# One of six dequantization steps moved from VectorE to ScalarE in a transformer layer on eight cores

## The edit

The third operation of each unit, `d3 = 2*d2 - 1` on 128x1024 bf16, is computed by ScalarE as an activation with scale 2 and a bias tile of -1, in place of a VectorE `tensor_scalar`. Its place in the program, its operands and its buffers stay. `p1`, the last VectorE operation of the unit, reads `d3`.

```diff
@@ -377,9 +377,10 @@
                 P.op("dve", lambda e: e.tensor_scalar(
                     d2[:, 0:n], d1[:, 0:n], 0x3F00, None, ALU.add), rd=[b1], wr=[b2])
-                P.op("dve", lambda e: e.tensor_scalar(
-                    d3[:, 0:n], d2[:, 0:n].bitcast(BF16), 2.0, 1.0,
-                    ALU.mult, ALU.subtract), rd=[b2], wr=[b3])
+                P.op("act", lambda e: e.activation(
+                    d3[:, 0:n], d2[:, 0:n].bitcast(BF16), AF.Identity,
+                    scale=2.0, bias=cs["negone"][:, 0:1]),
+                    rd=[b2, cB["negone"]], wr=[b3])
```

## The program it belongs to

```python
_FP4_LUT = [0.0, 0.5, 1.0, 1.5, 2.0, 3.0, 4.0, 6.0, -0.0, -0.5, ..., -6.0]
nib = w[:, :, None] >> shifts & 15
vals = _FP4_LUT[nib].reshape(out_f, in_p * 8)
w_dense = vals * s_full                       # [2*5632, 2048] and [2048, 5632]
...
xn = _layernorm(x)                            # x: (8, 4096, 2048)
# attention: 16 heads of 128, K and V from latents of 64, rope, causal softmax
# feed-forward: silu(gate) * up, down projection, RMS norm
x = x + attn(xn) @ proj_w + ffn(xn)
```

## Baseline

| | before |
|---|---|
| time, median of 3 runs | 10958.12 us |
| all runs | 10958.12, 10999.55, 10151.24 us |
| profiled execution | 10154.34 us; span of its slowest core 10152.8 us |
| cores of the profiled execution | 10083.5 to 10152.8 us |
| PE, DVE (VectorE), ACT (ScalarE), POOL (GpSimd) busy | 75%, 26%, 26%, 15% |

### Its profile

One profiled execution on the slowest core, in us unless ns is written; L12 is line 12 of the kernel. 1 busy time (PEld: TensorE's weight loads), 2 busy tenths in 40 slices (PEclk: granted clock), 3 DMA queues, 4 the chain that ended last, 5 costly groups with the idle time before them and its releaser, 6 DMA issues.

```text
span 10152.8 us, 97533 instructions; the slowest of 8 cores (10083.5 to 10152.8 us)
## 1 busy us (share of the span) xinstructions
PE 7642.1 (75%) x29821; PEld 2826.9 (28%) x30408; DVE 2677.6 (26%) x4704; ACT 2634.6 (26%) x4179; POOL 1495.6 (15%) x1104
## 2 busy tenths in 40 slices
PE   3445544777778888888888888888488768988885
PEld 1112211222222222222222222222233323433332
DVE  6888884443421011110111111110100100011121
ACT  1111110334334444444444444444000000000000
POOL 5677764333310000000000000000000000000000
PEclk8777767888889989999989999889799888999996
DMA  7445444322221222111121112121333333334332
GB/s 200 146 141 153 150 138 122 70 66 61 72 60 40 50 53 50 45 40 42 41 66 45 44 38 50 45 56 37 122 100 102 107 113 124 121 111 142 132 124 82
DMA packets 1097022, 888.44 MB, mean 88 GB/s; under 512 B 866259, under 2 KB 995284, under 8 KB 1072596
## 3 DMA queue, kind: packets, MB, share of 16 engines
q1 hardware_dynamic: 955092, 570.68, 20.7%
q10 hardware_dynamic: 104128, 196.11, 6.2%
q0 software_dynamic: 37312, 115.38, 3.9%
HBM read 640.79 MB, written 241.17 MB: 87 GB/s over the span
## 4 chain that ended last, share of the span: by engine, by line
PE 59%; DVE 16%; issue 8%; ACT 6%; DMA 6%; SPq 2%; POOL 1%; DVEq 1%; ACTq 0%; POOLq 0%
PE yd L1048 12%; PE gp L685 11%; PE up L685 10%; PE smp L830 6%; PE yps L832 5%; PE ap L906 5%; PE sp L801 4%; ACT pt L819 3%; PE qp L593 2%; DVE f0d2b L378 2%; SPq L176 2%; DVE f0d3b L380 1%; DMA ysl<-y_s 1%; DMA ht<-h_s 1%; DMA wqb<-wqb_s 1%
## 5 line engine op out<-in xcount | busy, mean ns | idle before, releaser
L819 ACT ACTIVATE pt<-sp,nbias 128x512 bf16<-128x512 f32 x1792 | 1218.4, 687 | 1091.7 <-PE sp L801 1055.3
L1048 PE MATMUL yd<-ht,dnw 128*128 128x512 bf16 x5511 | 1269.5, 389 | 75.3 <-DMA dnw<-wdn_s 34.9
L685 PE MATMUL gp<-xfq,guw 128*128 128x512 bf16 x5499 | 1297.6, 394 | 24.9 <-DMA guw<-wgu_s 13.2
L685 PE MATMUL up<-xfq,guw 128*128 128x512 bf16 x5499 | 1237.1, 379 | 7.0
L830 PE MATMUL smp<-pt,onesb 128*1 128x512 bf16 (+3 forms) x2304 | 884.0, 384 | 365.1 <-DVE pt L810 110.8
L801 PE MATMUL sp<-qh,ktb 128*128 128x512 bf16 (+3 forms) x2224 | 852.0, 393 | 126.8 <-DVE rbcs L855 120.3
L832 PE MATMUL yps<-pt,vtb 128*128 128x512 bf16 (+3 forms) x2272 | 899.5, 396 | 0.0
L696 DVE TENSOR_TENSOR hb<-sil,up 128x1024 bf16<-128x1024 bf16 x176 | 214.9, 1221 | 2566.2 <-PE up L685 2440.3
L1048 PEld LDWEIGHTS yd<-ht,dnw 128*128 128x128 bf16 x5632 | 552.5, 100 | 766.1 <-issue 159.8
L906 PE MATMUL ap<-pwb,ysl 128*128 128x512 bf16 x2008 | 480.2, 400 | 376.3 <-DMA ysl<-y_s 294.5
L685 PEld LDWEIGHTS gp<-xfq,guw 128*128 128x128 bf16 x5632 | 562.6, 101 | 699.4 <-issue 108.6
(11 more groups left out here) (92 smaller groups left out, 5666.9 us busy)
## 6 DMA issues: line engine op xcount, KB each, us to landing
guw<-wgu_s SPq DMA_DIRECT2D x1408, 128.0 KB, 3.1
dnw<-wdn_s ACTq DMA_DIRECT2D x64, 1408.0 KB, 6.5
wqb<-wqb_s SPq DMA_DIRECT2D x112, 512.0 KB, 5.3
wgu_s<-f0wo POOLq DMA_DIRECT2D x176, 256.0 KB, 2.8
h_s<-hb SPq DMA_DIRECT2D x352, 128.0 KB, 1.8
ht<-h_s SPq DMA_DIRECT2D x8, 5632.0 KB, 26.9
xts<-x SPq DMA_DIRECT2D x32, 1024.0 KB, 8.0
xq<-x ACTq DMA_DIRECT2D x64, 512.0 KB, 6.7
```

What stands on the lines that cost most here:

```text
L685: last = e.matmul(tgt[:, m * MW:(m + 1) * MW], guw_s[op_][:, cc * 256 + col: cc * 256 + col + 128], xf_s[:, cc * TQ + m * MW: cc * TQ + (m ...
L819: P.op("act", lambda e, sp_=sp_, pp=pp: e.activation(pt_s[pp][:], sps[sp_][:], AF.Exp, bias=cs["nbias"][:, 0:1], scale=SCALE), rd=[spsB[sp ...
L1048: last = e.matmul(yds[tti][:, m * DW:(m + 1) * DW], dnw_s[ccp][:, ic * 128:(ic + 1) * 128], ht_s[tti][:, ic * TT + m * DW:(ic) * TT + (m + ...
```

## On the chip

Slower: a run takes 1.1% more time than it did.

The changed kernel is slower: it takes 1.0112 times the time of the kernel before (95% interval 1.0079 to 1.0146), some 114 us of 10152. The lowest times of the two kernels are 10239.5 and 10151.24 us.

What follows compares the result with a forecast made beforehand. In stage 1 VectorE was taken as the fullest engine, with the chain of waits through its unit operations and GpSimd's products. Terms -50, +25, +21 and +18 sum to +14 us: 10167 us, range 10090 to 10240.

Steps and rivals of the forecast that it cites:

- the gain: Units up to 2,930 us: -0.1 us for each of some 180, -0.4 us for 80 behind a product; -50 us.
- the first slab: First slab of stage 1: `p1` waits for the q block's eviction, +1.6 us, 16 times; +25 us.
- stage 2: Every second unit's store stands in ScalarE's list ahead of the next `d3`: +0.5 us 36 times, +18 us.
- a shorter way from `d2` to `p1`: In a unit, 1.4 us from `d2` to `p1` becomes some 1.25 us with `d3` on ScalarE; -0.1 us taken.
- a neighbour would stand behind the product in `d3`'s place: On VectorE, `d4`, the operation after `d3`, would wait behind GpSimd's product in its place.
- The seven further slabs: Start of each: `p1` moves from 948.90 to 953.1 us, some 3 us of the 4.2 should last; +21 us.
- The strongest way to the other side: VectorE's own time is the whole price, `d4` does not wait: 268 us go, 9885 us; faster by over 2%: 0.03.

## Looking back

### Why the prediction was wrong

The kernel unpacks packed weights in 264 units. `d3` is the third operation of a unit; the change moved it from VectorE to ScalarE. `p1`, the last VectorE operation of the unit, reads it, and GpSimd's two products follow. In stage 1, eight slabs of 512 rows, a unit stands behind each of the 16 q blocks of a slab, and ScalarE's list has the eviction of the q product ahead of that unit's `d3`. The forecast was 10167 us, 14 us above the kernel before; the changed kernel takes about 10,265 us.

The main cause of the 1.12% is order, not work: in ScalarE's list `d3` stands behind the eviction of the q block, and so VectorE's `p1`, and GpSimd behind it, wait for TensorE's q product. Putting `d3` ahead of that eviction, with nothing taken off ScalarE, brought the end of stage 1 on core 4 from 1820 us to 1696 us, and on four cores to 1694 to 1708 us (1712 to 1733 before the change); the time, of one execution, was 10121 us. Adding only that wait to the kernel before, without moving any work, moved the end of stage 1 by 79 us, where the change moves it by 98 (medians of eight cores). That the wait costs was foreseen; how much it costs in the last slab was not. Of the 98 us between the forecast and the measured time the last slab gives about 50, the gain some 25, the first slab 15 to 20 and the six slabs between them 7; stage 2 takes some 10 off.

Point by point; a cost "with the gain taken out" is that of the changed kernel beside the one with `d3` ahead of the eviction, cores 4 to 7 of both:

- The gain was put at 50 us: 0.1 us a unit from a shorter way from `d2` to `p1`, and 0.4 us for 80 operations that had run behind a GpSimd product. That a neighbour would stand behind the product in `d3`'s place was right, though it was `d5` and not `d4`: its means rose from 452 and 427 ns to 729 and 1214 ns. The shorter way was mis-sized. ScalarE's `d3` took 1.15 us, not the 1.02 us of the row that I used, which reads another memory and has no bias tile; with the handovers `p1` starts 1.40 us after the end of `d2` when nothing is ahead (168.16 - 166.76 in the kernel with `d3` first), exactly as before. What is left is the pair of units behind each normed tile: from one tile to the next it takes 17.0 us in place of 17.8, some 24 us over 32 tiles. With the order mended stage 1 ended 25 us ahead of the kernel before (medians of cores 4 to 7), and stage 2 gave 7 to 10 us back. So the gain was half of what the sum had.
- The first slab was to cost 25 us, and cost 38, or 39 to 45 with the gain taken out. The mechanism was right, the size was not: I priced the wait of `p1` at 1.6 us, from the end of the eviction in the kernel before; it was 3.2 to 4.8 us in nearly every block, because VectorE's cast of the next q weights comes after `p1` and the q product after that cast, so the product itself came later. And in this new order `d1`, the first operation of the unit, stands behind GpSimd's product, at 2.33 us in 13 of the last 14 blocks, where before it took 0.42 us in 8 of them.
- The seven further slabs were to cost 3 us each. In six of them it is 4 us each with the gain taken out, or 2 us net (202.6 us a slab against 200.6 before). That step held.
- The seventh of these is the step that failed. I took the last slab for another such slab, 3 us, and it cost 52.6 us (52 to 58 with the gain taken out). Its units are of the down weights, stored by SyncE and ScalarE in turn, and SyncE's store stands ahead of the q weight loads. I had counted the stores only in stage 2. The price of one wait was read where it is paid once; here it lies on a ring that it passes eight times (product, store, weight load, q product, eviction, `d3`, `p1`, product), with a 4.6 us weight load and a 6 us q product now added between `d3`'s inputs and GpSimd's product. With those stores moved from SyncE's list to ScalarE's this slab took 215.6 us with `d3` on ScalarE and 195.8 us with it on VectorE, so the price fell to 19.8 us. With `d3` ahead of the eviction and the stores left where they were the slab cost nothing more than before: 244 to 248 us, against 246 to 251 before the change.
- Stage 2 was to cost 18 us for stores ahead of `d3`, and cost 7 to 10. There three units come at a time, with one or two of their stores in ScalarE's list. The 12 groups that end on a unit stored by SyncE, and so have a ScalarE store just ahead of their last `d3`, reach ScalarE's `Ln` mostly 0.7 to 0.8 us later than before, counted from their first `d2`, and the other 12 mostly 0.2 us later.
- The strongest way to the other side, 268 us saved, did not come: VectorE's busy time fell by only 45.6 us in all, and 327.5 us of waiting came in.

The Trainium skill, on its page "PSUM — Partial Sum Buffer", section "Engine vs sequencer instructions", calls the queues of ScalarE, VectorE and GpSimd strict FIFO. By that rule an operation inherits every wait of what stands ahead of it, and the trace agrees: in a block of the first slab `d2` was ready at 160.21 us, the eviction ahead of `d3` waited for the q product until 162.72 us, and `d3` started at 163.20 us.

### What to carry to other kernels

Before an operation moves to a less busy engine, read that engine's list at the very place: what stands ahead of the operation, and what that waits for. The moved operation takes over that wait, and passes it to all that reads its result. Look at each stage apart, also at its last slab, for rings (chains of waits that close on themselves) through an engine that stores and loads in one list; a wait on a ring is paid at every turn. Here one exchange, of `d3` and the eviction in ScalarE's list, mended it.

### What the runs showed of the hardware

A 128x1024 activation with a bias tile, bf16 from SBUF to SBUF, took 1147 to 1152 ns in all 264 cases, where the same size out of PSUM without one (`sil`) took 1024 ns. A table change took 1283 ns; none was added for Identity, as both kernels have 291. By the Trainium skill, page "ScalarE: Activation LUTs", section "What ACT_TABLE_LOAD costs", an activation with a bias operand takes about 280 ns + 0.833 ns an element, so an estimate of 1133 ns here; the trace agrees within 20 ns.

A VectorE operation of a unit that comes while GpSimd's product is under way ends just after it: `d2`, `d3`, `d1` and, once `d3` was gone, `d5` mostly showed 2.1 to 2.3 us there in place of 0.43, while the rotation's products with an input in PSUM (`rs<-rop`) took 0.7 us in all 136 cases, beside a GpSimd product too. The Trainium skill, page "SBUF — State Buffer", section "Who interferes with whom", tells of one port pair that VectorE and GpSimd lock against each other for a whole instruction; the trace agrees, and the consequence for this change is that time taken off VectorE there was not time won.

Not foreseen at all: in the kernel before, moving eight stores from SyncE to ScalarE shortened the last slab by 51 us (246.8 to 195.8; over the cores from 246 to 251 to 196 to 200). An idle queue with a waiting store in it is no idle queue for the load behind it.
